# First attention: all eight output tiles of a finished group ahead of the next group's query products

### Which function is being tuned?

```python
q_lat = rmsnorm(hidden_states @ q_a_w, q_a_norm_w)
q = (q_lat @ q_b_w).reshape(b, s, H, QKD).transpose(0, 2, 1, 3)      # 128 plain + 64 rotary
...
q_pe = rope_interleaved(q_pe, pos)
scores = (einsum('bhqd,bhkd->bhqk', q_nope, k_nope) + einsum('bhqd,bhkd->bhqk', q_pe, k_pe)) * QKD ** (-0.5)
...
attn = jax.nn.softmax(where(mask, scores, -inf), axis=-1)
out = einsum('bhqk,bhkd->bqhd', attn, v).reshape(b, s, H * VD)
return out @ o_w                                                       # added to x
```

### Which lines change?

`EARLY` is the number of output tiles of the older group that come ahead of the query products. It goes from 3 to `TT`, which is 8. On TensorE the loop `for t in range(EARLY): output(g - 1, t)` then makes all tiles, and the `output` behind a product is never reached; on VectorE `for t in range(EARLY): add(g - 1, t)` adds all of them ahead of the first cosine product, and the `add` between the products is never reached.

```diff
         absorb_bank = slot(1)
-        EARLY = 3
+        EARLY = TT
         pe_rows = slice(64, 128)
```

### What did one profiled run look like?

The page is one execution under the profiler, slowest core; times in us unless marked ns, Lnnn a source line. Parts: engine busy times, 40 slices in busy tenths (PEclk is TensorE's granted clock), DMA queues, the critical chain, the costliest instruction groups (busy, mean ns, idle before and its releaser), DMA issues. The chain is left out here.

```text
span 2671.2 us, 38512 instructions
## 1 busy us (share of the span) xinstructions
PE 2373.8 (89%) x13546; PEld 1970.9 (74%) x13578; DVE 1565.7 (59%) x3018; ACT 1205.3 (45%) x2497; POOL 860.4 (32%) x959
## 2 busy tenths in 40 slices
PE   5589439988898986899799999999999999998998
PEld 3456227766676665688689898988888898987786
DVE  6566866676666765633366666566666666666421
ACT  1345126666565663322355454545454554543311
POOL 0022035355443542003053534434352525321000
PEclk8799769999999998899899999999999999999999
DMA  4022010111101100301101000010101010002200
GB/s 152 21 80 67 20 65 5 56 48 49 51 21 52 52 17 32 109 22 33 40 9 40 10 30 19 1 40 9 40 9 40 9 40 9 9 9 59 72 0 32
DMA packets 64046, 98.68 MB, mean 37 GB/s; under 512 B 6778, under 2 KB 35194, under 8 KB 62330
## 3 DMA queue, kind: packets, MB, share of 16 engines
q1 hardware_dynamic: 54074, 78.50, 9.0%
q10 hardware_dynamic: 9792, 17.83, 2.1%
HBM read 84.51 MB, written 15.99 MB: 38 GB/s over the span
## 5 line engine op out<-in xcount | busy, mean ns | idle before, releaser
L1957 POOL TENSOR_SCALAR a_prob<-a_prob,a_rec 128x768 f32<-128x768 f32 x256 | 233.8, 913 | 587.0 <-DVE a_rec L2226 587.0
L2121 ACT ACTIVATE a_ph<-psum 128x768 fp32r<-128x768 f32 x256 | 208.0, 812 | 429.6 <-PE psum L1998 429.6
L2231 DVE TENSOR_TENSOR a_pl<-psum,a_ph 128x768 fp32r<-128x768 f32 x256 | 244.9, 957 | 116.4 <-ACT a_ph L2121 116.1
L2220 DVE TENSOR_REDUCE a_nmax<-psum 128x1 f32<-128x768 f32 x256 | 244.3, 954 | 54.7 <-PE psum L87 53.6
L87 PE MATMUL psum<-a_ph,a_vh 128*128 128x256 f32 x768 | 234.7, 306 | 10.4 <-DVE a_ol L2237 9.3
L2114 ACT ACTIVATE a_prob<-psum,a_nmax 128x768 f32<-128x768 f32 x256 | 230.0, 898 | 17.6 <-DVE a_nmax L2220 16.4
L87 PE MATMUL psum<-a_pl,a_vh 128*128 128x256 f32 x768 | 216.7, 282 | 0.0
L87 PE MATMUL psum<-a_ph,a_vl 128*128 128x256 f32 x768 | 216.7, 282 | 0.0
L1998 PE MATMUL psum<-ident,a_prob 128*128 128x128 f32 x1536 | 211.3, 274 | 5.4 <-DVE a_pl L2231 2.8
L1998 PEld LDWEIGHTS psum<-ident,a_prob 128*128 128x128 f32 x1536 | 178.6, 140 | 23.1 <-issue 10.5
L87 PE MATMUL psum<-a_kh,a_qh 128*128 128x384 f32 x512 | 173.6, 339 | 1.4 <-DVE a_ql L2245 1.4
(11 more groups left out here) (280 smaller groups left out, 6593.9 us busy)
## 6 DMA issues: line engine op xcount, KB each, us to landing
a_raw<-in_group SPq DMA_DIRECT2D x8, 2048.0 KB, 8.2
a_raw<-in_group SPq DMA_DIRECT2D x8, 1536.0 KB, 7.4
g_wl<-dequantised SPq DMA_DIRECT2D x22, 512.0 KB, 3.6
dq_v<-in_nf ACTq DMA_DIRECT2D x35, 256.0 KB, 2.7
dequantised<-dq_turned ACTq DMA_DIRECT2D x33, 256.0 KB, 2.1
a_raw_o<-in_wo SPq DMA_DIRECT2D x16, 512.0 KB, 3.7
ix_raw<-in_idx_wq SPq DMA_DIRECT2D x16, 256.0 KB, 2.7
g_wl<-dequantised SPq DMA_DIRECT2D x44, 48.0 KB, 2.2
```

The costliest lines, as they stand in the source:

```text
L1957: nc.gpsimd.tensor_scalar(prob[:, v % 2, :], prob[:, v % 2, :], rec[:, v % 2:v % 2 + 1], 1.0, ALU.mult, ALU.mult).then_inc(normed, 1)
L2121: nc.scalar.activation(key_tiles(ph[:, (v // 2) % 2, :, (v % 2) * P:(v % 2 + 1) * P]), turned_banks, ACT.Copy).then_inc(pt_hi, 1)
L2220: nc.vector.tensor_reduce(nmax[:, s:s + 1], c.psum[:, 2 * s:2 * s + 2, 0:HK], mybir.AxisListType.XY, ALU.max, negate=True).then_inc(maxed, 1)
L2231: nc.vector.tensor_tensor(key_tiles(pl[:, m, :, cols]), turned_banks, f32(key_tiles(ph[:, m, :, cols])), ALU.subtract).then_inc(pt_lo, 1)
```

### How long did it take before?

| | |
|---|---|
| median of 3 runs | 2672.5 us (2671.02 to 2674.02) |
| profiled execution, its own time | 2672.99 us |
| its span in the trace | 2671.2 us |
| TensorE busy | 2373.8 us, 89% |
| VectorE busy | 1565.7 us, 59% |
| ScalarE busy | 1205.3 us, 45% |
| GpSimd busy | 860.4 us, 32% |
| additions of output tiles (line 1567) | 64, first at 440.3 us, last at 1046.0 us |
| cosine products (line 1598) | 64, first at 368.4 us, last at 981.7 us |

### What happened to the run time?

The edit cost 2.0% of the run time.

The changed kernel takes 2729.04 us (median of 3 runs, 2717.42 to 2735.71) against 2672.5 us: a ratio of 1.0203 (95% interval 1.0159 to 1.0247). It is slower beyond the noise, by about 2%; whether by more than 2% is not decided. In six more executions, beside the kernel before at 2673.33 us, it took 2721.78 us (2717.33 to 2737.74), a ratio of 1.0176, interval 1.0159 to 1.0193. The profiled execution took 2729.04 us. Page of the kernel after: the span, busy time by engine, and the TensorE clock in 40 slices (tenths of full speed).

What follows compares the result with a forecast made beforehand. The chain of VectorE, GpSimd and ScalarE behind each query product, not TensorE, was taken as the bound. Chain start 7.35 us later, less 1.5 to 2 us returned: about 5.5 us in seven groups, 38.5 us; 2711 us, between 2697 and 2722.

Steps and rivals of the forecast that it cites:

- the cause: Query-product stage of the first attention: the chain handling each product bounds it; tiles moved ahead start that chain later.
- the clock: TensorE's clock: the prediction has no term for any change in it.
- the sum: Seven groups: each ends about 5.5 us later, 7 x 5.5 = 38.5 us, giving 2711 us.
- The late start: Ahead of a group's query products: first product about 7.8 us later, the chain about 7.35 us later.
- the terms 0.7 and 7.2: TensorE ahead of the products: about 0.7 us lost as output 3 waits for the first addition; five more outputs, 7.2 us.
- The prediction's measure of TensorE's room: Query-product stage: once no outputs are left to fill gaps, TensorE is busy only 9.22 of 14.10 us.
- What the chain gives back: Seven steps between cosine products: five additions leave VectorE's queue, 24.5 us becomes 23.0, returning 1.5 to 2 us.
- The strongest way to no loss: Chain freed of additions runs at GpSimd's two passes, roughly 2.6 us a step, gives back 6.5 us; about 2677 us.

### Why was the prediction wrong?

The forecast was slower, 2711 us between 2697 and 2722 us; the first median was 2729 us, the second 2721.8 us. The direction and the cause held. Two steps failed: what the chain of VectorE, GpSimd and ScalarE would give back was put nearly three times too high, and the clock was put at nothing. With the first at its measured size the sum gives 2672.5 + 48.0 = 2720.5 us; the rest of the first median is the clock. That the second median lies just inside the range is no merit of the sum, since the first error is in it too.

**Main cause: five tiles that had cost nothing now hold up the start of every group.** Between the query products TensorE had room, because each product must pass VectorE, GpSimd and ScalarE, and that chain sets the pace. With the five tiles left out of their old places the kernel did not get faster at all: 2690.8 us against 2674.8 us. Part of that is a lower clock, but a group that ran at the full clock from its first output tile on was not shorter either: 84.55 us from there to the next group, against 83.70. Ahead of the products the chain has nothing to work on yet; in one such stretch of 16.06 us GpSimd was not busy at all. From the first tile to the first product a group took 12.37 us instead of 4.40 us, and the whole group 92.26 us instead of 85.40 at the full clock, which makes 48.0 us over seven groups. With two tiles moved ahead instead of five it took 8.14 us there and the kernel 2701.6 us, 26.8 us above the kernel before. The place ahead of all products is not the only bad one: with the five tiles in one block behind the first two products the kernel took 2721.9 us, and the chain stood still for 5.67 us in the middle.

**The late start: right.** The chain starts with the cosine product, VectorE's first work on a query product. The prediction said that the first query product would come about 7.8 us later and the chain 7.35 us later, of which 0.7 us is the wait of the fourth tile for the first addition. In the trace the product came 7.97 us later, 7.11 us for five tiles and 0.86 us for the wait, and the first cosine product 7.97 - 0.60 = 7.37 us later. That the latter is so close is partly luck: the terms 0.7 and 7.2 add up to 7.9, not 7.8, and the chain gained 0.60 us on the product where 0.45 us had been taken. The prediction's measure of TensorE's room, busy 9.22 of 14.10 us, took in 5.58 us behind the last cosine product; ahead of it TensorE was busy 5.21 of 8.52 us, so the room was there.

**What the chain gives back: the first step that failed.** The prediction took 1.5 to 2 us a group, over the seven steps from the first to the last cosine product, for the additions that leave VectorE's queue. At the full clock it was 0.67 us. Six of the seven steps gave what was expected: 19.2 us instead of 21.0 us, 1.84 us less. The last step took most of it back, 4.70 us instead of 3.53 us. Timelines around it in the third group, after and then before. On VectorE stand the cosine product ahead of it, the split (the subtraction that makes the low part of a query product), the dequantisation and the last cosine product, and below them the GpSimd pass at the split.

```profile
561.50 0.69 DVE L1598 TENSOR_TENSOR a_vc<-psum,a_cosq 64x512 f32<-64x512 f32 x1
...
563.31 1.45 DVE L1589 TENSOR_TENSOR a_ql<-a_qf,a_qh 128x512 fp32r<-128x512 f32 x1 [0.44 <-ACT a_qh L1480]
564.69 1.48 DVE L479 TENSOR_SCALAR dq_plane_d<-dq_v 128x512 f16<-128x512 f32 x1
566.20 0.69 DVE L1598 TENSOR_TENSOR a_vc<-psum,a_cosq 64x512 f32<-64x512 f32 x1
...
562.95 1.27 POOL L1302 TENSOR_TENSOR a_sw<-a_sw,a_sinq 64x512 f32<-64x512 f32 x1 [0.33 <-DVE a_sw L1601]
```

```profile
548.69 0.69 DVE L1598 TENSOR_TENSOR a_vc<-psum,a_cosq 64x512 f32<-64x512 f32 x1
...
550.09 0.69 DVE L1589 TENSOR_TENSOR a_ql<-a_qf,a_qh 128x512 fp32r<-128x512 f32 x1
550.70 1.49 DVE L479 TENSOR_SCALAR dq_plane_d<-dq_v 128x512 f16<-128x512 f32 x1
552.22 0.69 DVE L1598 TENSOR_TENSOR a_vc<-psum,a_cosq 64x512 f32<-64x512 f32 x1
...
550.14 1.77 POOL L1302 TENSOR_TENSOR a_sw<-a_sw,a_sinq 64x512 f32<-64x512 f32 x1 [1.05 <-DVE a_sw L1601]
```

There was never an addition in that step. Without additions the split (line 1589) stands ready 0.44 us before its input, and then it starts inside a GpSimd pass (562.95 to 564.22) and takes 1.45 us. With them every second split came late enough to find its input there and no pass under way, and took 0.69 us, as at 550.09. The wait of 0.44 us and the 0.76 us more make up the longer step. The prediction read the rhythm of a group without additions, and said that the last step would hold dequantisation in both, but did not see that the split ahead of it changes. The start 7.37 us later, less 0.67 us, with 0.15 us behind the chain, makes 6.86 us a group instead of 5.5 us: 48.0 us instead of 38.5 us.

**The strongest way to no loss,** that without additions the chain would run at 2.6 us a step, the length of GpSimd's two passes, did not come: in the middle of a group a step took 3.29 us, because the split and the GpSimd passes keep each other waiting. (By its own numbers this way would give back 24.5 - 7 x 2.6 = 6.3 us instead of 6.5, and the time 2679 instead of 2677 us.) Timelines of the kernel after, GpSimd and then VectorE:

```profile
543.88 1.27 POOL L1302 TENSOR_TENSOR a_sw<-a_sw,a_sinq 64x512 f32<-64x512 f32 x1 [19.65 <-DVE a_sw L1601]
...
549.77 1.27 POOL L1302 TENSOR_TENSOR a_sw<-a_sw,a_sinq 64x512 f32<-64x512 f32 x1 [0.34 <-DVE a_sw L1601]
551.12 1.62 POOL L1307 TENSOR_TENSOR a_qf<-a_vc,a_sw 64x512 f32<-64x512 f32 x1
...
550.13 1.46 DVE L1589 TENSOR_TENSOR a_ql<-a_qf,a_qh 128x512 fp32r<-128x512 f32 x1 [0.43 <-ACT a_qh L1480]
551.62 0.69 DVE L1598 TENSOR_TENSOR a_vc<-psum,a_cosq 64x512 f32<-64x512 f32 x1
```

The first line shows GpSimd idle for 19.65 us ahead of a group's first pass (10.15 us before the change; the turn of this group ran partly at the lower clock). Below it the split starts at 550.13 inside the pass that ends at 551.04, and ends at 551.59, 0.55 us behind it; the next pass, at 551.12, takes 1.62 us instead of 1.27 to 1.29 us, since it in turn waits for the split. The Trainium skill, page "SBUF — State Buffer", section "Who interferes with whom", says that a VectorE instruction with two SBUF inputs contends with a GpSimd instruction that reads SBUF, that the lock on the ports they share is exclusive, and that the order of issue decides which of the two is blocked; these rows agree with it.

**The clock: put at nothing, the second step that failed.** In the first profiled execution 58.0 us were added to groups 1 to 7, 48.0 us of it by the late start; the other 10.0 us are more stretches at 1.2 GHz than before (ten instead of two), at the turn of a group, where its first tiles are made, and behind the last product. From one execution to the next this share varies: the changed kernel lay between 2717 and 2738 us in nine runs, its mean granted clock between 0.941 and 0.955. With the gaps between its products filled by matmuls whose result nobody reads, the clock stayed up behind the products, the lower clock came in two stretches as in the kernel before, and the time lay within 2721 to 2723 us; the loss of 47 us stayed. That sparse products bring the lower clock is not shown by this: with the five tiles left out and the same filling, TensorE was busy 22.7 of 26.6 us while the products ran, and the turn of five of the seven groups still ran at 0.63 or 0.64. Ahead of a slow turn TensorE paused for 2.0 us at most, and the same pause stands ahead of turns at the full clock, in the kernel before as well. What decides it stays open.

### What carries over to other kernels?

Work that fills the gaps of a chain is free only where it stands: take it out and see whether the time falls before it is counted as cost, and don't move it in front of the chain that it hides behind, where it costs its whole length (here 1.4 us a tile). One block in the middle of the chain was no better: behind two products it cost 6.6 us a group. An instruction that leaves the queue of an engine gives back less than its duration if the next one then meets another engine's: read the new rhythm through to its last step, not only the step time in the middle.

### What did the runs show that was not expected?

Taking work away from TensorE made the kernel slower: without five tiles in each of seven groups it took 16 us more. Most of that is the clock: from the turn of a group to its first product it took 9.17 us at a granted clock of 0.63 against 6.10 us at 1.00, and the chain then followed 0.6 us sooner. And VectorE's seven steps did not shorten when the additions shrank: with whole additions 24.5 us, with additions of 64 columns (0.23 us each) 25.1 us, with three of five left 25.0 us, with none 23.9 us.
